# Depth layer of a graph network: finding the selecting weight by counting four bits a round

## The edit

The selection no longer compares all pairs and makes no trip through memory. It first counts the nodes with a weight of 0 or more, to know on which side of zero the selecting weight lies, and turns the signs to suit. It then finds the bits of that weight, four in a round (three in the first), in eight rounds: each partition counts for each of 15 candidates (7 in the first round) how many of its 25 weights reach it, a product with a matrix of ones sums the counts over the partitions and gives them to all, and the number of candidates that reach the wanted count is the next four bits. Last, nodes above the weight are counted, and those equal to it are admitted in node order by a scan within the partition and a product with a triangular matrix across partitions.

```diff
--- before.py
+++ after.py
@@ -3044,9 +3044,13 @@
 def depth_layer(K, a):
 
 
     nc = K.nc
     SELECTED = N // 2 - 1
-    wrow = K.dram("wrow", (N,))
+    SHIFTS = (28, 24, 20, 16, 12, 8, 4, 0)
     S = Stage(K, "d_")
     with S.ctx:
         T = tuple(S.sb(f"T{i}", [128, 2, NT * 128], fp32r) for i in range(2))
@@ -3055,60 +3059,76 @@
         turn(K, "d1_", K.H, T, gate=(a["L2_ffn_wr"], a["L2_ffn_br"], 1, w), norm=(K.X, K.H))
         S2 = Stage(K, "da_")
         with S2.ctx:
-            row = S2.sb("row", [P, N])
-            order = S2.sb("order", [P, N + NT])
-            junk = S2.sb("junk", [P, N])
-            junk2 = S2.sb("junk2", [P, N])
-            minus = S2.sb("minus", [P, NT])
-            v = S2.sb("v", [P, 6, NT])
-            whole = S2.sb("whole", [P, NT], i32)
-            stored, loaded, masks, minus_ready, signs = (S2.sem(x) for x in ("st", "ld", "m", "mi", "si"))
+            steps = S2.sb("steps", [P, len(SHIFTS), 15], i32)
+            counts = S2.sb("counts", [P, 15], i32)
+            tried = S2.sb("tried", [P, 15], i32)
+            found = S2.sb("found", [P, 1], i32)
+            bits = S2.sb("bits", [P, 1], i32)
+            size = S2.sb("size", [P, NT])
+            over_ = S2.sb("over", [P, 15, NT])
+            mine = S2.sb("mine", [P, 15])
+            reached = S2.sb("reached", [P, 15])
+            c = S2.sb("c", [P, 6])
+            v = S2.sb("v", [P, 4, NT])
+            sums = S2.ps("sums", [P, 512])
+            made, counted, summed = S2.sem("m"), S2.sem("c"), S2.sem("s")
+            value = w[:, :, 0]
             with nc.Block() as block:
-                @block.sync
-                def _(sp):
-                    sp.dma_start(wrow.rearrange("(p t) -> p t", t=NT), w[:, :, 0]).then_inc(stored, 16)
-                    sp.wait_ge(stored, 16)
-                    sp.dma_start(row[:, :], wrow.partition_broadcast(P)).then_inc(loaded, 16)
 
                 @block.gpsimd
                 def _(pool):
-                    pool.memset(order[:, :], 1.0).then_inc(masks, 1)
-                    pool.wait_ge(masks, 1)
-                    pool.affine_select(out=order[:, :], in_=order[:, :], compare_op=ALU.is_gt, fill=1.0 / FAR, base=NT - 1,
-                                       pattern=[[-1, N + NT]], channel_multiplier=NT).then_inc(masks, 1)
-                @block.scalar
-                def _(act):
-                    link = S2.link(act, "la")
-                    act.wait_ge(minus_ready, 1)
-                    act.wait_ge(loaded, 16)
-                    for t in range(NT):
-                        link(act.activation(junk2[:, :], row[:, :], ACT.Sign, bias=minus[:, t:t + 1], accum_out=v[:, 0, t:t + 1]))
-                    act.sem_inc(signs, 1)
+                    pool.iota(counts[:, :], pattern=[[1, 15]], base=1, channel_multiplier=0).then_inc(made, 1)
+                @block.tensor
+                def _(pe):
+                    pe.wait_ge(counted, 1)
+                    pe.matmul(sums[:, 0:1], K.ones[0:P, 0:P], c[:, 0:1], start=True, stop=True).then_inc(summed, 1)
+                    for r in range(len(SHIFTS)):
+                        n = 7 if r == 0 else 15
+                        pe.wait_ge(counted, r + 2)
+                        pe.matmul(sums[:, 0:n], K.ones[0:P, 0:P], mine[:, 0:n], start=True, stop=True).then_inc(summed, 1)
+                    pe.wait_ge(counted, len(SHIFTS) + 2)
+                    pe.matmul(sums[:, 0:1], K.ones[0:P, 0:P], c[:, 0:1], start=True, stop=False)
+                    pe.matmul(sums[:, 0:1], K.before[0:P, 0:P], v[:, 2, NT - 1:NT], start=False, stop=True).then_inc(summed, 1)
 
                 @block.vector
                 def _(dve):
                     link = S2.link(dve, "l")
-                    dve.tensor_scalar(minus[:, :], w[:, :, 0], -1.0, None, ALU.mult).then_inc(minus_ready, 1)
-                    dve.wait_ge(loaded, 16)
-                    dve.wait_ge(masks, 2)
-                    for t in range(NT):
-                        link(dve.scalar_tensor_tensor(junk[:, :], row[:, :], w[:, t, 0:1], order[:, NT - 1 - t:NT - 1 - t + N],
-                                                      ALU.is_equal, ALU.mult, accum_out=v[:, 1, t:t + 1]))
-                    sign, ties, sooner, later, t1, rank = (v[:, i, :] for i in range(6))
-                    link(dve.tensor_copy(whole[:, :], ties))
-                    link(dve.tensor_copy(sooner, whole[:, :]))
-                    link(dve.tensor_tensor(t1, sooner, ties, ALU.is_gt))
-                    link(dve.tensor_tensor(sooner, sooner, t1, ALU.subtract))
-                    link(dve.tensor_tensor(later, ties, sooner, ALU.subtract))
-                    link(dve.tensor_scalar(later, later, -float(FAR), float(N), ALU.mult, ALU.add))
-                    link(dve.tensor_tensor(rank, later, sooner, ALU.add))
-                    dve.wait_ge(signs, 1)
-                    link(dve.tensor_tensor(rank, rank, sign, ALU.add))
-                    link(dve.scalar_tensor_tensor(wts[:, :, 0], rank, 2.0 * SELECTED, w[:, :, 0], ALU.is_lt, ALU.mult))
+                    dve.scalar_tensor_tensor(v[:, 0, :], value, 0.0, K.ones[0:P, 0:NT], ALU.is_ge, ALU.mult, accum_out=c[:, 0:1]).then_inc(counted, 1)
+                    dve.wait_ge(made, 1)
+                    for r, shift in enumerate(SHIFTS):
+                        n = 7 if r == 0 else 15
+                        ins = dve.tensor_scalar(steps[:, r, 0:n], counts[:, 0:n], shift, None, ALU.logical_shift_left)
+                    link(ins)
+                    dve.wait_ge(summed, 1)
+                    link(dve.tensor_scalar(c[:, 1:2], sums[:, 0:1], float(SELECTED), None, ALU.is_ge))
+                    dve.tensor_scalar(c[:, 2:3], c[:, 1:2], 2.0, -1.0, ALU.mult, ALU.add)
+                    link(dve.tensor_scalar(c[:, 3:4], c[:, 1:2], 2.0 * SELECTED - N - 1, N - SELECTED + 1.0, ALU.mult, ALU.add))
+                    link(dve.tensor_scalar(size[:, :], value, c[:, 2:3], None, ALU.mult))
+                    for r, shift in enumerate(SHIFTS):
+                        n = 7 if r == 0 else 15
+                        if r > 0:
+                            link(dve.tensor_tensor(tried[:, 0:n], steps[:, r, 0:n], over(bits[:, 0:1], [P, n]), ALU.bitwise_or))
+                        of = (tried[:, 0:n] if r > 0 else steps[:, 0, 0:n]).bitcast(fp32)
+                        link(dve.tensor_tensor(over_[:, 0:n, :], over(size[:, :].unsqueeze(1), [P, n, NT]), over(of.unsqueeze(2), [P, n, NT]), ALU.is_ge))
+                        dve.reduce_sum(mine[:, 0:n], over_[:, 0:n, :], AX.X).then_inc(counted, 1)
+                        dve.wait_ge(summed, r + 2)
+                        link(dve.scalar_tensor_tensor(reached[:, 0:n], sums[:, 0:n], c[:, 3:4], K.ones[0:P, 0:n], ALU.is_ge, ALU.mult, accum_out=c[:, 4:5]))
+                        link(dve.tensor_scalar(found[:, :] if r > 0 else bits[:, :], c[:, 4:5], float(1 << shift), None, ALU.mult))
+                        if r > 0:
+                            link(dve.tensor_tensor(bits[:, :], bits[:, :], found[:, :], ALU.bitwise_or))
+                    link(dve.tensor_tensor(c[:, 5:6], bits[:, :].bitcast(fp32), c[:, 2:3], ALU.mult))
+                    dve.scalar_tensor_tensor(v[:, 0, :], value, c[:, 5:6], K.ones[0:P, 0:NT], ALU.is_gt, ALU.mult, accum_out=c[:, 0:1])
+                    link(dve.tensor_scalar(v[:, 1, :], value, c[:, 5:6], None, ALU.is_equal))
+                    dve.tensor_tensor_scan(v[:, 2, :], v[:, 1, :], v[:, 1, :], 0.0, ALU.add, ALU.bypass).then_inc(counted, 1)
+                    dve.wait_ge(summed, len(SHIFTS) + 2)
+                    link(dve.tensor_copy(c[:, 1:2], sums[:, 0:1]))
+                    link(dve.tensor_scalar(v[:, 2, :], v[:, 2, :], c[:, 1:2], float(SELECTED), ALU.add, ALU.is_le))
+                    link(dve.tensor_tensor(v[:, 2, :], v[:, 2, :], v[:, 1, :], ALU.mult))
+                    link(dve.tensor_tensor(v[:, 3, :], v[:, 2, :], v[:, 0, :], ALU.add))
+                    link(dve.tensor_tensor(wts[:, :, 0], v[:, 3, :], value, ALU.mult))
 
         add_into(K, "d2_", K.X, K.H)
         feed_forward(K, "d3_", [T], 8, a["L2_ffn_w1"], a["L2_ffn_b1"], a["L2_ffn_w2"], a["L2_ffn_b2"], ACT.Gelu_apprx_tanh, K.X, by_tile=wts,
```

## The computation

```python
def _L2_ffn_ref(x, attention_mask, wr, br, w1, b1, w2, b2):      # x: 1 x 3125 x 256
    weights = (jnp.einsum('bsd,do->bso', x, wr) + br)[..., 0]    # one gate weight per node
    k = max(1, int(CAPACITY * s))                                # CAPACITY = 0.5, s = 3125
    kk = k - 1 if k > 1 else 1                                   # 1561 nodes
    _, idx = jax.lax.top_k(weights, k)                           # ties: the earlier node first
    sel_idx = idx[:, :kk]
    sel = jnp.take_along_axis(x, sel_idx[:, :, None], axis=1)
    h = jax.nn.gelu(jnp.einsum('bkd,dh->bkh', sel, w1) + b1)
    y = jnp.einsum('bkh,hd->bkd', h, w2) + b2
    w_sel = jnp.take_along_axis(weights, sel_idx, axis=1)
    y = y * w_sel[..., None]
    processed = jnp.zeros_like(x).at[batch_idx, sel_idx].set(y)
    return processed + x
```

## The kernel as it stood

| | |
|---|---|
| median of three executions | 6318.16 us |
| the profiled execution | 6310.46 us |
| its span on the core | 6308.7 us |
| mean granted TensorE clock | 0.827 |
| busy PE, DVE, ACT, POOL | 4232.6, 3775.0, 1675.1, 3007.6 us |

### Its profile

One profiled execution on the slowest core, in us unless ns is written; L12 is line 12 of the kernel. 1 busy time (PEld: TensorE's weight loads), 2 busy tenths in 40 slices (PEclk: granted clock), 3 DMA queues, 4 the chain that ended last, 5 costly groups with the idle time before them and its releaser, 6 DMA issues. The chain is left out here.

```text
span 6308.7 us, 78796 instructions
## 1 busy us (share of the span) xinstructions
PE 4232.6 (67%) x24756; PEld 3682.5 (58%) x24756; DVE 3775.0 (60%) x8196; ACT 1675.1 (27%) x2189; POOL 3007.6 (48%) x2769
## 2 busy tenths in 40 slices
PE   0125787888546989952888862658749796289865
PEld 0114666666435888842766751655439696278864
DVE  7874888878514445442888873530178686743434
ACT  2312333333212222200222220111126464512211
POOL 0004777777554777204888753537437372320000
PEclk9757898999866999975889985778969897689977
DMA  9313555555402222114777761013212121001100
GB/s 108 4 31 117 176 181 176 179 175 179 137 15 68 63 61 56 27 50 140 238 231 238 245 204 39 14 38 97 78 48 78 57 76 41 14 5 66 60 13 23
DMA packets 544885, 606.13 MB, mean 96 GB/s; under 512 B 257025, under 2 KB 456877, under 8 KB 543214
## 3 DMA queue, kind: packets, MB, share of 16 engines
q1 hardware_dynamic: 400793, 340.34, 20.2%
q0 software_dynamic: 143808, 262.13, 14.1%
HBM read 409.18 MB, written 212.53 MB: 99 GB/s over the span
## 5 line engine op out<-in xcount | busy, mean ns | idle before, releaser
L637 POOL DMA_INDIRECT dense<-copies,cell x784 | 878.2, 1120 | 611.1 <-issue 329.3
L1386 POOL DMA_INDIRECT m_got<-mB,m_at x392 | 414.1, 1056 | 140.3 <-issue 140.3
L975 POOL DMA_INDIRECT t_trec<-natural,edge x392 | 399.3, 1019 | 153.7 <-issue 119.2
L1386 POOL DMA_INDIRECT m_got<-mA,m_at x392 | 402.1, 1026 | 134.3 <-issue 121.7
L1561 PE MATMUL m_prod<-m_W,m_xT 128*128 128x256 f32 x1568 | 392.6, 393 | 0.0
L1561 PEld LDWEIGHTS m_prod<-m_W,m_xT 128*128 128x128 f32 x1568 | 282.8, 190 | 78.4 <-issue 47.6
L1921 PE MATMUL t_hp<-t_T,t_w1l 128*128 128x320 f32 x1280 | 289.9, 314 | 28.4 <-DVE t_c2b L1854 25.3
L2337 POOL DMA_INDIRECT a_got<-aKV,idx x256 | 265.2, 1036 | 76.7 <-issue 76.7
L1838 DVE CAST t_hidl<-t_hid 128x640 fp32r<-128x640 f32 x160 | 84.6, 529 | 334.1 <-ACT t_hid L1969 331.4
L1515 ACT ACTIVATE m_act<-m_pre 128x1024 f32<-128x1024 f32 x98 | 103.6, 1057 | 679.6 <-DVE m_pre L1453 679.6
L1551 PE MATMUL m_tp<-ident,m_xn 128*128 128x128 f32 x784 | 129.9, 320 | 221.6 <-DVE m_xn L1493 221.0
(11 more groups left out here) (774 smaller groups left out, 14062.5 us busy)
## 6 DMA issues: line engine op xcount, KB each, us to landing
sums<-a_out SPq DMA_DIRECT2D x49, 1088.0 KB, 6.2
sums<-m_out SPq DMA_DIRECT2D x98, 512.0 KB, 3.7
dense<-m_blank SPq DMA_DIRECT2D x196, 195.3 KB
s_w<-in_L_ffn_w SPq DMA_DIRECT2D x16, 1024.0 KB
g1b_count<-dense SPq DMA_DIRECT2D x75, 183.1 KB
g2b_count<-dense SPq DMA_DIRECT2D x75, 183.1 KB
rec<-t_trec POOLq DMA_DIRECT2D x28, 476.0 KB
dense<-copies,cell POOLq DMA_INDIRECT x784
```

The costliest lines, as they stand in the source:

```text
L637: pool.indirect_dma_start(K.dense[k], bass.IndirectOffsetOnAxis(ap=K.cell[k][:, t:t + 1], axis=0), K.copies[:, t:t + 1], None, bounds_chec ...
L975: pool.indirect_dma_start(self.got[slot][:, j, :], None, self.K.natural, bass.IndirectOffsetOnAxis(ap=self.K.edge[:, t:t + 1], axis=0)).th ...
L1386: pool.indirect_dma_start(got[slot][m][:, j, :], None, tables[m], bass.IndirectOffsetOnAxis(ap=at[slot][:, j, c:c + 1], axis=0)).then_inc( ...
```

## Measured

The edit saved 1.2% of the run time.

The changed kernel takes 6240.98 us (median of four executions, 6231.44 to 6253.26) against 6313.91 us before (four executions, 6308.97 to 6327.38). The ratio is 0.9882 with a 95% interval of 0.9858 to 0.9906: 59 to 90 us faster, 74.5 us in the middle. The profiled execution took 6231.44 us, with a span of 6229.7 us, 79.0 us shorter than the span before.

What follows compares the result with a forecast made beforehand. The prediction took the selection, alone on the path for some 105.5 us, as the bound; 2.5 for signs and shifts, 21.5 for rounds and 3.5 behind make 27.5, so 6318 - 78 = 6240 us, between 6223 and 6258.

Steps and rivals of the forecast that it cites:

- The selection is wholly on the path: Selection block, 5340.14 to 5446.83 us: nothing else runs in its some 105.5 us, so the program loses whole what it loses.
- VectorE's comparisons set the old pace: Old selection from 5355.82 us: 25 comparisons of 3.48 us on VectorE set the pace, with ScalarE beside them.
- The price of the new block: New selection block, small steps alternating between VectorE and TensorE: 27.5 us in place of 105.5, so 78 us go.
- signs and shifts: Steps ahead of the rounds in the new selection: about 2.5 us.
- the rounds: New selection: seven rounds of 2.8 us and a shorter first one, 21.5 us together.
- the last counts: End of the new selection: last counts, the scan and five small steps, about 3.5 us together.
- A round: New selection: candidates 0.22, comparison 0.55, reduction 0.5, product 0.8, counting step 0.32, and twice 0.22: 2.8 us.
- The comparison of 375 elements: VectorE step in a round, 15 x 25 elements: about 0.5 us by 1461 ns for 1250, entered as 0.55.
- the reduction: VectorE step in a round, over 375 elements: about 0.5 us, by 2273 ns for 2048.
- The product with its way back: TensorE product in a round and its way back: at most 1.1 us as waited for a pair, 0.8 taken for one.
- the small steps: Small VectorE steps in the new selection: 0.185 us each, about 0.22 with the link.
- TensorE's rest might have bought clock for later: Stages behind the selection: clock 0.73 from about 0.85, over 90 us more, about 6335 us; given little, slower outcome 0.015.

## Review

### Why the prediction was right

The forecast was 6240 us, between 6223 and 6258. The time fell from 6313.91 to 6240.98 us because the selection, which runs alone between two points that every engine waits at, shrank from 105.6 to 25.4 us: 25 all-pairs comparisons, 3.52 us apart, became eight rounds of at most 2.69 us. From the last gate step to the add behind the selection the traces show 108.27 us before and 28.04 after, 80.23 less; the three other parts of the span changed by -0.85, +0.63 and +1.45 us, which together gives the 79.0 us by which the profiled span is shorter.

Point by point:

- **The selection is wholly on the path, so what it loses the program loses.** Right. With the selection left out altogether the kernel took 6201.07 us, 97 to 118 us less than before, for 105.65 us less between gate and add. With the eight rounds run four times over it took 6297.67 us, 10 to 25 us less than before, for 18.41 us less there. No engine had work of another stage to go on with: in the old selection's 105.6 us TensorE ran nothing and GpSimd only the selection's own two steps, 5.5 us.
- **VectorE's comparisons set the old pace, ScalarE's beside them hardly less.** Right. With only the comparisons for ties left out of the old kernel, VectorE lost 88 us of work and the path 13.87 us, because ScalarE's 25 signs, 3.03 us each, then ended last. With both sets left out the path lost 87.97 us. Replacing VectorE's half alone would therefore have won little. ScalarE's half alone was not taken out in any run; in the trace of the kernel before it ended at 5431.47 us, 12 us ahead of VectorE's, so that little is to be expected there too.
- **The price of the new block, 27.5 us from rows of other stages.** Right within 2.1 us, each of the three terms a little high: 2.5 us for signs and shifts was 1.66 (5339.29 to 5340.95 us), 21.5 for the rounds was 20.67, 3.5 for the last counts was 3.0. A round was taken as 2.8 us and is 2.69. Inside a round errors cancelled. The comparison of 375 elements was put at 0.55 us with its link, the gap to the next step, and takes 0.55 us itself, 0.59 from start to start; the reduction was put at 0.5 and takes 0.54. Plain scaling of the long rows used for them (1461 ns for 1250 elements, 2273 ns for 2048) gives only 0.44 and 0.42 us; the prediction wrote about 0.5 for both, and was still low. The product with its way back was put at 0.8 us and takes 0.69, from the end of the reduction to the next VectorE step, and the small steps were a little high too. The Trainium skill, "VectorE: DVE Perf Modes", section "The TRN2 errata", gives an fp32 addition of two tiles, of N elements to a partition, (N+151)/0.96 ns. Estimated from it, 375, 175 and 25 elements take 548, 340 and 183 ns; the rows of this case, shown below, have 550, 342 and 185: it agrees.
- **TensorE's rest might have bought clock for later.** The rival said that TensorE's long rest in the old selection had bought the high clock of the stages behind. Rightly given little. Directly ahead of the feed-forward TensorE rested 135.2 us before, 29.8 in the changed kernel and 29.7 with the selection left out; from its first product to the end these took 834.9, 836.4 and 833.8 us. With the comparisons for ties left out it rested 122.2 us, with all comparisons left out 47.5, with the rounds four times over 29.4, and took 834.4, 833.1 and 834.8 us. The granted clock is 0.84 to 0.85 in all six, and the order of the times does not follow the rest. In the changed kernel the clock is at 0.50, the lower level of 1.2 GHz, through the selection and in the 6 us from the first product on, and 1.00, the level of 2.4 GHz, in the 20 us behind them; before it was 0.50 through the selection, then 0.57 and 1.00. The Trainium skill, "TensorE: Matmul & The Clock Gate", section "What's actually happening", says that the gate follows how busy TensorE has been recently; by that a rest saves up nothing, and the traces agree. The reason that the prediction gave, that low-clock stretches follow idle ones, holds only in part in the trace of the kernel before: from 5630 to 5660 us TensorE was busy for 6.2 of 30 us, and the clock was 0.50 from 5640 to 5670 and 1.00 from 5680 to 5710 us; but it was 0.50 too from 5315 to 5335 us, ahead of the selection, where the records of TensorE's products fill all 20 us. One number in this rival was too low: the products behind are 644 us of TensorE's time, not 570, so that the rival's loss, put at over 90 us, would have been 106.

The landing within 1 us of the predicted 6240 is chance. The base was 6318 us, the median of three executions, and with a fourth it is 6313.91; the block shrank by 80 us and not by 78; and identical stages ahead differ by 22 us between executions. With 6313.91 us and the 80.23 us of the traces it would have been 6234. The mechanism held, and the three terms to within 1 us each.

The changed kernel's VectorE steps by line, with the mean in ns of one behind the total:

```profile
L3114 DVE TENSOR_TENSOR da_over<-da_size,da_tried 125x375 f32<-125x375 f32 x7 | 3.8, 550 | 0.2
...
L3114 DVE TENSOR_TENSOR da_over<-da_size,da_steps 125x175 f32<-125x175 f32 x1 | 0.3, 342 | 0.0
...
L3131 DVE TENSOR_TENSOR d_wts<-da_v,d_w 125x25 f32<-125x25 f32 x1 | 0.2, 185 | 0.0
```

### What to carry to other kernels

A block between barriers, in which nothing else runs, is worth its whole length; price its replacement step by step from rows of like kind elsewhere in the trace, with the link to the next step in every term. A long row scaled down to a short one comes out too low: here 0.44 us by scale for a comparison that took 0.55. A selection by rank needs no comparison of all pairs: counting candidates by bits costs here 2.69 us for four bits over 3125 values, of which 0.69 us is the sum over partitions by a product with ones, and 25.4 us in all, where 105.6 were needed. Where single executions differ by more than the gain, read the gain between two fixed points of the traces on either side of the change, and see that the stretches outside it did not move.

### What the runs showed of the hardware

A step of 25 elements on VectorE took 2.72 us at the head of the old selection (L3093, from 5340.14 to 5342.86 us), where one of the same kind and size takes 0.18 us at its end. It began 0.05 us after a memset on GpSimd that lasted as long. The kernel before, in order of time:

```profile
5340.09 2.72 POOL L3076 MEMSET da_order<- 125x3150 f32 x1 [47.32 <-POOLq L100]
...
5444.85 0.18 DVE L3107 TENSOR_SCALAR da_v<-da_v 125x25 f32<-125x25 f32 x1
```

With the ties or all comparisons taken out of the old kernel the pair is there again, 2.72 us for the VectorE step; in the new block, whose GpSimd step is 0.15 us long, no VectorE step on 25 elements takes over 0.25 us. The Trainium skill, "SBUF — State Buffer", section "Who interferes with whom", says that the two engines share a pair of ports, which VectorE needs for some of its instructions only, and that the one that issues second is then blocked until the other's instruction ends; the rows agree, and they show the wait as busy time and not as idle. No run changed the memset alone, so that it is the cause rests on the timing of the pair in three traces and on that page. It cost nothing here, since the block then waited 13 us for its weights anyway.
